# Attention block: keys in one column sweep, queries for a pair of batches, maxima packed into two turns

## The edit

Keys: each half is projected by four matmul instructions of 363 columns (two float32 pairs) instead of twelve of 121. Queries: the normalised rows of two batches are turned together, by four transposes in every second turn, copied out together (128 x 400, by ScalarE), and one half of the query features for both batches is projected in each turn (four instructions of 200 columns). The bias of the queries is added by ScalarE, after the keys of group 1, no longer by VectorE. Because of the pairs, masking an odd batch's queries waits for nothing of its own turn, and rows are normalised two batches further ahead. Maxima: the two half-heads of a feature group go to different columns of one tile, so two transposes turn them; VectorE then needs two masked multiply-adds in place of one add. Buffers are shared anew (`attn` lies in `xn[1]`, `attnT` in `att`), with the waits that this needs. The input statistics are taken for 8 batches a turn in 3 turns instead of 6 in 4.

```diff
-EARLY, AT_ONCE = 24, 6
+EARLY, AT_ONCE = 24, 8
...
-        xn = sb("xn", [S, DIM])
-        xnT = sb("xnT", [P, KT, S])
-        q_all = sb("q_all", [P, KT, S])
+        xn = [sb(f"xn{u}", [S, DIM]) for u in range(2)]
+        xnT = sb("xnT", [P, KT, 2 * S])
+        q_all = sb("q_all", [P, 2, KT, S])
-        neg_max = sb("neg_max", [P, HG, P])
+        neg_max = sb("neg_max", [P, KT, P])
-        attn = sb("attn", [S, HEADS, HD])
-        attnT = sb("attnT", [P, KT, S])
+        attn = xn[1][:].rearrange("p (h d) -> p h d", d=HD)
+        attnT = att[:, 0:KT, :]
...
             def mask_queries(b):
-                pool.wait_ge(q_copied, b + 1)
-                at_least(pool, less_ready, b - 1)
+                pool.wait_ge(q_copied, b // 2 * 2 + 2)
+                at_least(pool, less_ready, 2 * (b - 1))
...
+            def queries_out(n):
+                act.wait_ge(q_psum, n + 1)
+                at_least(act, q_ready, n // 2 * 2)
+                g = n % 2
+                nc.scalar.activation(q_all[:, :, g, :], banks[:, QUERIES, 0:2 * S].rearrange("p (b s) -> p b s", b=2),
+                                     ACT.Identity, bias=bq_bk[:, 0, g:g + 1], scale=1.0).then_inc(q_copied, 1)
...
-                if valid(i + 2):
-                    xnT_out(i + 2)
+                if i % 2 and valid(i + 3):
+                    xnT_out((i + 3) // 2)
...
                 if valid(i + 1):
                     keys_out(i + 1, 1)
+                if valid(i + 3):
+                    queries_out(i + 3)
...
-                v_.tensor_tensor(q_less[b % 2][:].rearrange("p (g h) s -> p g h s", h=2),
-                                 banks[:, MAXIMA, 0:HG * S].rearrange("p (g h s) -> p g h s", g=KT, h=2),
-                                 qT[b % 2][:].rearrange("p h g s -> p g h s"), ALU.add).then_inc(less_ready, 1)
+                for half in range(2):
+                    v_.scalar_tensor_tensor(q_less[b % 2][:].rearrange("p (g h) s -> p h g s", h=2)[:, half],
+                                            banks[:, MAXIMA, 0:KT * S].rearrange("p (g s) -> p g s", g=KT), mask_sb[:, 3 - half:4 - half],
+                                            qT[b % 2][:, half], ALU.mult, ALU.add).then_inc(less_ready, 1)
...
-            for i in range(-2, B):
+            for i in range(-3, B):
-                if later:
-                    queries_out(i + 2)
-                if valid(i + 3):
-                    normalized(i + 3)
+                if valid(i + 5):
+                    normalized(i + 5)
...
+            def project_queries(n):
+                g = n % 2
+                pe.wait_ge(xnT_ready, n // 2 + 1)
+                if n == 1:
+                    pe.wait_ge(q_copied, 1)
+                at_least(pe, max_ready[1], HG * (n - 2) + 1)
                 for k in range(KT):
+                    done = nc.tensor.matmul(banks[:, QUERIES, 0:2 * S], wq[:, k, g * P:(g + 1) * P], xnT[:, k, :],
+                                            start=(k == 0), stop=(k == KT - 1))
...
-                for m in range(3):
-                    for k in range(KT):
-                        done = nc.tensor.matmul(banks[:, KEYS[g], m * KC:(m + 1) * KC], wk[:, k, g * P:(g + 1) * P], c_in[b % 2][:, k, m * KC:(m + 1) * KC],
-                                                start=(k == 0), stop=(k == KT - 1))
+                for k in range(KT):
+                    done = nc.tensor.matmul(banks[:, KEYS[g], 0:KVP], wk[:, k, g * P:(g + 1) * P], c_in[b % 2][:, k, :],
+                                            start=(k == 0), stop=(k == KT - 1))
...
-                for c in range(HG):
-                    done = nc.tensor.transpose(banks[:, MAXIMA, c * S:(c + 1) * S], neg_max[0:S, c, :], ident[0:S, 0:S])
+                for g in range(KT):
+                    done = nc.tensor.transpose(banks[:, MAXIMA, g * S:(g + 1) * S], neg_max[0:S, g, :], ident[0:S, 0:S])
...
-                if later:
-                    turn_x(i + 2)
+                if i % 2 and valid(i + 3):
+                    turn_x((i + 3) // 2)
...
-                if later:
-                    project_queries(i + 2)
+                if valid(i + 3):
+                    project_queries(i + 3)
```

More of the change, by code:

```diff
@@ L349, in store @@
                 pool.dma_start(x_rows[:, b, :], rows[:, b, :]).then_inc(stored[which], 16)
-            for i in range(-2, B + 1):
+            for i in range(-3, B + 1):
                 if valid(i + 2):
@@ L435, in normalized @@
             def normalized(b):
-                at_least(dve, xnT_psum, b)
+                at_least(dve, xnT_psum, b // 2)
+                if b % 2:
+                    at_least(dve, attnT_psum, b - 5)
                 if b == FIRST:
                     dve.wait_ge(x_inverted, 1)
[L439 to L445, removed]
+                normalize(nc, xn[b % 2][:], rows[:, b, :], mean, rstd, b).then_inc(xn_ready, 1)
             def values_out(b, m):
@@ L497, in input_statistics @@
                 at_least(dve, x_aggregated, AT_ONCE * n)
-                for b in some_of(n)[AT_ONCE // 3 * third:AT_ONCE // 3 * (third + 1)]:
+                for b in some_of(n)[AT_ONCE * third // 3:AT_ONCE * (third + 1) // 3]:
                     dve.wait_ge(others_in[(b - FIRST) // 8], 16)
@@ L545, in _ @@
             normalized(0)
+            normalized(1)
             dve.wait_ge(gate_ready, 1)
@@ L549, in _ @@
             dve.wait_ge(cleared_rows, 16)
-            for i in range(-2, B):
-                after, later, before = valid(i + 1), valid(i + 2), valid(i - 1)
+            for i in range(-3, B):
+                after, before = valid(i + 1), valid(i - 1)
                 if 1 <= i <= AT_ROOT:
@@ L670, in scores @@
                     at_least(pe, att_ready, b - 1)
-                    if b < B - 1:
-                        pe.wait_ge(xnT_ready, b + 2)
+                    if b % 2 == 0 and b + 2 < B:
+                        pe.wait_ge(xnT_ready, b // 2 + 2)
                     else:
```

56 lines of the change are left out of this document (27 added, 29 removed).

## The program it belongs to

```python
q = (query @ Wq.T + bq).reshape(B, -1, HEADS, HEAD_DIM)     # query: layer-normalised x, 100 rows
k = (key @ Wk.T + bk).reshape(B, -1, HEADS, HEAD_DIM)       # key, value: the context, 361 rows
v = (value @ Wv.T + bv).reshape(B, -1, HEADS, HEAD_DIM)
scores = jnp.einsum('bqhd,bkhd->bhqk', q, k) * scale
attn = jax.nn.softmax(scores, axis=-1)
out = jnp.einsum('bhqk,bkhd->bqhd', attn, v).reshape(B, -1, DIM)
return out @ Wo.T + bo                                      # then x + tanh(g) * out
```

## Baseline

| what | value |
|---|---|
| median of three runs | 3226.05 us (3225.2 to 3228.95) |
| the profiled execution, its own time | 3228.17 us |
| its span, first to last instruction | 3226.4 us |
| TensorE (PE) busy, share of the span | 2892.8 us, 90% |
| PE weight loads (PEld) | 1622.5 us, 50% |
| VectorE, ScalarE, GpSimd busy | 1313.3, 816.5, 812.0 us |
| granted TensorE clock, mean | 0.949 |
| the attention block | from the start to about 650 us |

### Its profile

One profiled execution on the slowest core, in us unless ns is written; L12 is line 12 of the kernel. 1 busy time (PEld: TensorE's weight loads), 2 busy tenths in 40 slices (PEclk: granted clock), 3 DMA queues, 4 the chain that ended last, 5 costly groups with the idle time before them and its releaser, 6 DMA issues. The chain is left out here.

```text
span 3226.4 us, 72224 instructions
## 1 busy us (share of the span) xinstructions
PE 2892.8 (90%) x29920; PEld 1622.5 (50%) x29921; DVE 1313.3 (41%) x2657; ACT 816.5 (25%) x2154; POOL 812.0 (25%) x759
## 2 busy tenths in 40 slices
PE   7999999989999999999999999999999974009698
PEld 5677776644444444444444444478566643007455
DVE  5655555523233233232332332364222256986311
ACT  3444444421111111111111111131222246472111
POOL 2111111002222222222222222234444421004243
PEclk9999999989999999999999999999999987558799
DMA  6000100130000000000000000051222263005143
GB/s 240 27 26 26 31 26 26 40 111 24 16 24 17 17 24 16 24 18 16 24 18 23 18 18 23 18 204 45 43 46 46 44 173 99 0 1 208 48 116 75
DMA packets 78396, 164.20 MB, mean 51 GB/s; under 512 B 11787, under 2 KB 51567, under 8 KB 73110
## 3 DMA queue, kind: packets, MB, share of 16 engines
q1 hardware_dynamic: 53588, 104.04, 10.2%
q0 software_dynamic: 21456, 40.57, 5.7%
q10 hardware_dynamic: 3074, 15.45, 1.3%
HBM read 119.63 MB, written 40.37 MB: 50 GB/s over the span
## 5 line engine op out<-in xcount | busy, mean ns | idle before, releaser
L1061 PE MATMUL gru_ps_rz<-whh,scratch 128*32 128x512 f32 x6400 | 708.4, 594 | 0.0
L856 POOL TENSOR_TENSOR scratch<-scratch 128x1024 f32<-128x1024 f32 (+3 forms) x246 | 369.5, 1527 | 818.6 <-DVE stat L870 657.4
L1061 PEld LDWEIGHTS gru_ps_rz<-whh,scratch 128*32 128x32 f32 x6400 | 197.7, 110 | 453.3 <-issue 453.3
L1066 PE MATMUL gru_ps_n<-whh,scratch 128*32 128x256 f32 x6400 | 363.6, 379 | 0.0
L990 DVE TENSOR_TENSOR scratch<-scratch,state 128x256 f32<-128x256 f32 x100 | 51.0, 510 | 665.7 <-ACT scratch L1019 665.7
L1066 PEld LDWEIGHTS gru_ps_n<-whh,scratch 128*32 128x32 f32 x6400 | 207.7, 110 | 180.3 <-issue 59.9
L457 DVE TENSOR_REDUCE att_neg_max<-att_banks 100x2 f32<-100x722 f32 x256 | 221.3, 907 | 135.1 <-PE att_banks L687 135.1
L1019 ACT ACTIVATE scratch<-gru_ps_rz 128x512 f32<-128x512 f32 x100 | 59.7, 597 | 724.7 <-PE gru_ps_rz L1061 724.7
L377 ACT ACTIVATE att_probsT<-att_banks 121x600 f32<-121x600 f32 x256 | 154.7, 671 | 249.4 <-PE att_banks L729 249.4
L1038 PE MATMUL gru_ps_rz<-wih,scratch 128*32 128x512 f32 x1600 | 191.7, 597 | 3.1 <-POOL scratch L958 3.1
L2377 PE MATMUL e_ps_g<-align_reach,ident 32*121 32x101 f32 x64 | 10.9, 326 | 196.9 <-DVE align_reach L2183 195.3
(11 more groups left out here) (396 smaller groups left out, 4316.5 us busy)
## 6 DMA issues: line engine op xcount, KB each, us to landing
table<-in_w SPq DMA_DIRECT2D x16, 1024.0 KB, 6.8
states<-state SPq DMA_DIRECT2D x100, 128.0 KB
scratch<-states SPq DMA_DIRECT2D x25, 512.0 KB, 3.6
whh<-in_whhT POOLq DMA_DIRECT2D x8, 1536.0 KB, 19.5
att_c_in<-in_ctxT SPq DMA_DIRECT2D x32, 363.0 KB, 3.0
dist_ctx<-in_ctxT SPq DMA_DIRECT2D x32, 363.0 KB, 3.5
align_ctx<-in_ctx_rows SPq DMA_DIRECT2D x32, 363.0 KB
whh<-in_guT ACTq DMA_DIRECT2D x8, 1024.0 KB, 12.0
```

Of the source, the lines that this page charges most:

```text
L856: done = nc.gpsimd.tensor_tensor(last.prod[:, row:row + rows, :], a, b, ALU.mult)
L1061: last = nc.tensor.matmul(ps_rz[quarter(q), :], stateT[c % 2][:, quarter(c // 2)], rz_columns(whh, c, q), start=False, stop=(c == GC - 1))
L1066: last = nc.tensor.matmul(ps_n[quarter(q), 0:GQ], stateT[c % 2][:, quarter(c // 2)], n_columns(whh, c, q), start=(c == 0), stop=(c == GC - 1))
```

## Timing with the edit

New time over old: 0.9949, so faster.

The changed kernel takes 3210.64 us in the median (3204.83 to 3214.21), as against 3225.34 (3224.85 to 3228.95) for the kernel before beside it: a ratio of 0.9949, with a 95% interval of 0.9937 to 0.9960. That is 14.7 us less; 13.0 were forecast, and the time lies in the range.

A forecast was written before the change was run, and what follows sets the result against it. TensorE's own stream sets the pace. Gains of 17.9 us (keys 6.7, bias 5.8, maxima 5.4) less costs of 4.9 make -13.0, median 3226.05 to 3213.0 us; its own range 3209 to 3218, whole range 3206 to 3220.

The forecast's parts named there:

- Keys: 61 key groups from turn 0 on: each 1.41 us instead of 1.52, 0.11 shorter, -6.7 us.
- maxima: Two transposes instead of four in 32 turns, first multiply-add ready in time: -5.4 us.
- bias: Queries' bias on ScalarE: 0.15 us less in turns 0 to 25, 0.47 in turns 26 to 29, -5.8 us.
- The first rival: Freed time meets new waits at the multiply-add or exponential; 1.8 us of gain left, 3224.3 us; chance 0.10.
- Queries at nothing: Queries projected by four instructions of 200 columns: gain 0, since the maxima end last.
- rows for a pair at +2.0: Rows turned for a pair: costs 0.17 us in odd turns, gives 0.03 in even ones, +2.0 us.
- The mask beside the normalised rows: GpSimd's mask beside VectorE's L102 in odd turns: taken as 0, at most 1.4 us kept for the range.
- The second rival: L102 in even turns held as in its first execution; odd turns lose 31.8 us, 3244.8 us; chance 0.05.
- Input statistics: Eight batches a turn: 0.9 us of lateness in turns 1 and 3 instead of three times 0.2, +1.2 us.
- The transfer: Turn 1, keys waiting for their context: what turns 0 and 1 save before it is lost, +0.5 us.
- Fill: Pipeline's fill: keys late, first scores near 25.1 us instead of 23.8, +1.2 us.
- third rival: Pair's turns, fill and statistics cost nothing; 4.4 us more gain, 3208.6 us; chance 0.17.

The follow-up runs named there:

- rows earlier: Changed kernel with rows normalised right after the output's addition, ahead of the values' and maxima's steps on VectorE: 3213.91 us, ratio 0.9960.
- with filler: Changed kernel with 53 extra identity transposes into unread PSUM columns where TensorE waits in the block's last two turns: 3211.31 us, ratio 0.9953.
- the repeat: The changed kernel measured once more with nothing edited: 3207.03 us as against 3226.01, ratio 0.9937.
- with short queries: Changed kernel with queries projected in eight matmuls of 100 columns instead of four of 200: 3208.05 us as against 3225.72, ratio 0.9936.

## Looking back

### Why the prediction was right, point by point

**What bounds the kernel.** TensorE's stream, read as distances between starts, held: four of the five forecast distances came out to 0.01 us (1.41 forecast and 1.42 measured for the keys, 1.76 and 1.76, 0.18 and 0.18, odd turns 0.2 longer and 0.20). The mean turn was to be about 0.45 shorter; it is 18.87 - 18.38 = 0.49.

**Keys, maxima, bias.** 6.7, 5.4 and 5.8 us were forecast, from 0.22, 0.17 and 0.15 a steady turn, and the steady turns of the runs with one part each lost 0.22, 0.17 and 0.17. The estimate for the keys, 0.30 a matmul from the earlier trace rows plus two gaps, gave 0.11 a group, and 0.11 was measured. The maxima's 0.6 us of cover also held: the two multiply-adds take 417 ns each in the changed kernel, forecast between 0.36 and 0.45, and L738 starts 0.60 after they do:

```profile
314.87 0.75 DVE L469 SCALAR_TENSOR_TENSOR att_q_less<-att_banks,att_head_mask,att_qT 128x200 f32<-128x200 f32 x2
```

That is 0.42 for the first, ready at 315.29, with 0.18 to spare until 315.47 (0.15 forecast). The first rival, that these gains meet new waits at the multiply-add or the exponential, therefore did not come about. The maxima alone did meet one, L102 in six turns, which the prediction did not price under the maxima; in the changed kernel, with rows normalised further ahead, late rows are left in turns 1, 3 and 27 only.

**Queries at nothing, rows for a pair at +2.0.** Both as forecast, and both by the same reading: the earlier trace rows, a turn that lacks the work in question, already showed what ends last without it.

**The mask beside the normalised rows.** The second rival needed L102 held up. The neighbours do meet, in ten steady turns, GpSimd's mask of an odd batch and then L102 on VectorE:

```profile
315.76 0.85 POOL L342 TENSOR_TENSOR att_qT<-att_q_all,att_head_mask 128x400 f32<-128x400 f32 x1 [0.23 <-DVE att_q_less L469]
```

```profile
316.40 0.40 DVE L102 TENSOR_SCALAR att_xn<-rows_x,mean_x,rstd_x 100x256 f32<-100x256 f32 x1
```

The mask runs to 316.61 by the trace, and L102 begins at 316.40 and takes its usual 0.40. The Trainium skill ("SBUF — State Buffer", Who interferes with whom) says that a `tensor_scalar` in a mode that takes the shared ports is blocked by a GpSimd instruction that started first; in these rows L102 isn't, with the reservations that GpSimd's spans are rough and that no trace shows the mode. So the 0 taken there was right. In the fill the kernel still shows what the prediction had seen in the earlier trace rows: two L102 take 1.48 and 1.54 us, beside memsets of GpSimd of 1.38 and 1.52.

**Input statistics: the place was right, the size was not.** 0.9 of lateness was forecast for turn 1 and for turn 3, in place of three times 0.2. It was 0.19 and 0.89, and the three times 0.2 went: net +0.4 instead of +1.2, the difference being turn 1. The row of turn 3:

```profile
94.25 0.56 PE L626 MATMUL att_banks<-ident,att_xn 100*128 100x100 f32 x4 [0.82 <-DVE att_xn L102]
```

What made up part of the difference was not foreseen: turn 27 takes 19.00 us, 0.52 more than another odd turn, for the same reason, since the `early_output` steps of that turn stand ahead of L102 for the last pair. The prediction had read those steps for the bias and not for the rows.

**The transfer.** The keys of turn 1 wait 1.26 us for their DMA (1.10 in the earlier trace rows) and turn 1 gains 0.04 where a steady turn gains 0.49. That is the +0.5 of the prediction, in these two profiles. In the other eight the same wait took from 0.40 (maxima alone) to 2.31 us (rows earlier), so the term can't be told from what the transfer does by itself.

**Fill: the step that failed.** The order of the work was as told, its sum was somewhat too long, and the clock decided more than either. The first scores were to start near 25.1 us, at the half clock of before. The keys' exit ends at 22.21 + 1.20 = 23.41 (24.2 forecast), and then:

```profile
23.55 0.54 PE L626 MATMUL att_banks<-ident,att_xn 100*128 100x100 f32 x4 [1.38 <-ACT att_kT L378]
24.02 0.87 PE L695 MATMUL att_banks<-att_kT,att_qT 32*100 32x361 f32 x8
24.81 1.49 PE L649 MATMUL att_banks<-att_c_in,att_wk 128*128 128x363 f32 x4
26.23 0.87 PE L695 MATMUL att_banks<-att_kT,att_qT 32*100 32x361 f32 x8
```

The keys here take 1.42, their time at full clock. In the kernel with filler, whose fill has the same instructions, they take 2.71:

```profile
23.85 0.90 PE L626 MATMUL att_banks<-ident,att_xn 100*128 100x100 f32 x4 [1.39 <-ACT att_kT L378]
24.68 1.54 PE L695 MATMUL att_banks<-att_kT,att_qT 32*100 32x361 f32 x8
26.15 2.79 PE L649 MATMUL att_banks<-att_c_in,att_wk 128*128 128x363 f32 x4
28.86 1.48 PE L695 MATMUL att_banks<-att_kT,att_qT 32*100 32x361 f32 x8
```

There the first L738 starts at 39.66; in the first profile it starts at 36.40, in the repeat at 37.06. The kernel before, with the clock at half until 28.9 us, had 38.96. (The traces record the clock from its first rise on; that it is at half until then is read from the lengths, as in the two listings.) So with the clock at half until 30.2 us, 1.3 longer than before, the first scores start at 24.68 (25.1 forecast, 23.86 before) and the first L738 starts 39.66 - 38.96 = 0.7 us later. In the kernel with short queries the clock rises at 27.9 us and the first L738 starts at 38.55, 0.4 earlier than before. At a like clock the change thus costs the fill 0.7 us at most (1.2 forecast); the clock's earlier rise is worth 2.6 to 3.3. The forecast took the clock of before for granted and should have put this in the range as a term of its own. Whether the change itself brings the early rise is not shown: in four of the six profiles with it the lasting rise comes at 21.5 to 23.2 us, in the four without it at 27.8 to 30.2.

**"Nothing behind 650 us changes."** The stages that follow differ by +1.3 in sum, of which the alignment stage alone has +3.5 (121.5 before; 121.6 to 125.0 in the six profiles with the change). Nothing in the change touches them, and the six differ among themselves by as much.

**The sum at a like clock.** Turn 25's half-clock stretch of 3.4 us is in the trace of before (at 530.6) and in the repeat (at 518.1), where the turn takes 22.61 and 22.19; it is not in the first profile, at 20.63. So of its -1.98 only 0.4 is the change, and of turn 0's -1.17 only 0.49, without the gap of 0.68. The turns' -17.6 come to about -15.4. With +0.7 for the fill and 18.68 - 18.78 = -0.1 for the tail, the change is worth about 14.8 us up to the end of the block (estimate, from these rows), as against 13.0 forecast. The difference is mainly in the statistics (0.8), the bias (0.6) and the fill (0.5), less 0.3 for turn 27; statistics and fill are terms of the third rival, of which a part came true.

**Where luck came in.** The 13.9 us between the two profiles lie near the 13.0 because the clock's part nearly cancels: +5.0 in the tail against some -3.3 in the fill and -1.6 in turn 25. Measured again, the changed kernel gained 19.0 us (the repeat) and 17.7 (with short queries). The repeat lies beyond the 17.4 of the prediction's best case, though in its range; in its profile the fill is 1.9 us shorter than before and the stages behind the block 2.0, and neither is in the prediction's sum.

**What stays open.** Why the clock rises at 22.0, 23.2 or 30.2 us in the fill and falls or doesn't in the tail was not settled, nor whether the change has a part in it. The tails begin alike: TensorE waits 1.28 us for ScalarE, and 0.24 soon after, in the execution that loses the clock and in the one that keeps it. Splitting the pair's four transposes over two turns, which could give back the 0.17 of the odd turns, needs a second buffer of turned rows for which there is no room, and was not tried.

### What to carry to other kernels

A turn of the same loop that lacks a piece of work (the last one, the one of an edge) already prices the removal of that piece: what ends last there is what will end last afterwards. Here it put the shorter query matmuls at nothing and the bias's move at 0.15, before any run. And costs are read as distances from start to start, each against the wait behind it, since modelled ends overlap and busy shares hardly move (98.6% to 97.3% of the steady stretch for a gain of 0.49 us in 18.87).

### What the runs showed of the hardware that had not been expected

The same instructions get different clocks from one execution to the next. The tail of the block took 18.65 to 18.68 us in four profiles of kernels with this change, two of them with filler, and 23.67 and 22.39 in two, each time with a granted clock of 0.50 for a stretch of 10 to 24 us. In turn 25, TensorE waits 2.08 us for an exponential in every execution; in one the clock stays up, in the other it falls:

```profile
515.29 0.87 PE L695 MATMUL att_banks<-att_kT,att_qT 32*100 32x361 f32 x8 [2.08 <-ACT att_probsT L384]
...
517.78 1.12 PE L665 MATMUL att_banks<-att_wv,att_c_in 128*121 128x256 f32 x4
518.74 0.34 PE L703 MATMUL att_banks<-ident,att_neg_max 100*128 100x100 f32 x2
```

```profile
516.61 0.87 PE L695 MATMUL att_banks<-att_kT,att_qT 32*100 32x361 f32 x8 [2.08 <-ACT att_probsT L384]
...
519.85 1.94 PE L665 MATMUL att_banks<-att_wv,att_c_in 128*121 128x256 f32 x4
521.63 0.34 PE L703 MATMUL att_banks<-ident,att_neg_max 100*128 100x100 f32 x2
```

The first is the first profile of the changed kernel, the second its repeat: L665 takes 0.96 from start to start in the one and 1.78 in the other. Differences of 2 to 5 us between two profiles of this kernel can be the clock's alone. A single profile before and after would have given the change a tail that costs 4.9 us, and only the repeat shows that the same instructions can do without it.
